# The last attention of a four-layer block: where its first scores, its variances and its squares are computed

## The diff under test

Scores of the first half of tile 0 are issued on TensorE among the query products, behind those of tiles 10 and 11. The variances are read and raised in three parts, tiles 0 to 7, 8 to 11 and 12 to 15, and the Exps of tiles 0, 8 and 12 wait for one part each. For the tiles from 8 on, VectorE adds the two halves of the squares, so that TensorE sums one half and not two; the squares of tiles 8 to 11 have a buffer of their own. The sums of the last pair stand behind the scores of tile 1, in another PSUM bank. ScalarE runs one small Exp ahead of the last query eviction.

```diff
+        q_sq2 = probs_t[:, :, :].rearrange("p s (j n) -> p s j n", j=2)
...
+        QV = ((0, 8), (8, 12), (12, NT))
...
-            upto(pool, "qkv.mean", 1)
-            TT(q_rms[:, :], q_var[:, :], consts[:, 0:1].to_broadcast([P, NT]), ALU.pow).then_inc(sem("qkv.rms"), 1)
+            for i, (t0, t1) in enumerate(QV):
+                upto(pool, "qkv.mean", i + 1)
+                TT(q_rms[:, t0:t1], q_var[:, t0:t1], consts[:, 0:1].to_broadcast([P, t1 - t0]), ALU.pow).then_inc(sem("qkv.rms"), 1)
...
                 def exp(t, c, u):
                     act.wait_ge(sem("att.subbed"), n0 + NC * t + c + 1)
+                    if A == 3 and c == 0 and t in (8, 12):
+                        upto(act, "qkv.rms", t // 4)
...
+            act.activation(kdec[:, 1:2], kdec[:, 0:1], ACT.Exp, scale=-1.0)
             query_out(NT - 2)
             upto(act, "qkv.rms", 1)
             attention(3)
...
-            def query_variance():
-                upto(dve, "qkv.sum", NT)
-                dve.tensor_scalar(q_var[:, :], bank(4, NT), HD / D, HD * RMS_EPS, ALU.mult, ALU.add).then_inc(sem("qkv.mean"), 1)
+            def query_variance(t0, t1):
+                upto(dve, "qkv.sum", t1)
+                dve.tensor_scalar(q_var[:, t0:t1], bank(7 if t0 >= 12 else 4, t1, t0), HD / D, HD * RMS_EPS, ALU.mult, ALU.add
+                                  ).then_inc(sem("qkv.mean"), 1)
...
                 if t >= 8:
-                    upto(dve, "qkv.sum", t - 6)
-                dve.tensor_tensor(q_sq[:, t // 2 % 4], q, q, ALU.mult).then_inc(sem("qkv.sq"), 2)
+                    if t >= 12:
+                        upto(dve, "qkv.sum", t - 6)
+                    sq = squares_of(t)
+                    seq(dve.tensor_tensor(sq, q, q, ALU.mult))
+                    dve.tensor_tensor(sq[:, 0], sq[:, 0], sq[:, 1], ALU.add).then_inc(sem("qkv.sq"), 2)
+                else:
+                    dve.tensor_tensor(squares_of(t), q, q, ALU.mult).then_inc(sem("qkv.sq"), 2)
...
-            for t in range(NT - 8, NT, 2):
-                query_squares(t)
+            first_maxima, first_subtract = softmax_steps(3)
+            query_squares(8)
+            query_variance(0, 8)
+            query_squares(10)
+            first_maxima(0, 0, 0)
+            query_squares(12)
+            first_subtract(0, 0, 0)
+            query_variance(8, 12)
+            query_squares(14)
+            query_variance(12, NT)
...
-                scores(0, 0, 0)
-                if A == 3:
-                    last_sums()
+                if A == 0:
+                    scores(0, 0, 0)
                 scores(0, 1, 0)
 
                 for t in range(NT):
                     u = t % 2
-                    if A == 3 and t == 0:
-                        upto(pe, "qkv.mean", 1)
                     if t + 1 < NT:
                         scores(t + 1, 0, 1 - u)
+                    if A == 3 and t == 0:
+                        query_sums(NT - 2)
+                        upto(pe, "qkv.mean", 2)
...
             def query_sums(t):
 
                 upto(pe, "qkv.sq", t + 2)
-                for u in range(2):
-                    for j in range(2):
-                        op = mm(ps[:, 4, t + u:t + u + 1], q_sq[:, t // 2 % 4, j, u * P:(u + 1) * P], ones8[:, 0:1], start=(j == 0),
-                                stop=(j == 1))
+                if t == 8:
+                    upto(pe, "qkv.mean", 1)
+                b, halves = (4, 2) if t < 8 else (4, 1) if t < 12 else (7, 1)
+                for u in range(2):
+                    for j in range(halves):
+                        op = mm(ps[:, b, t + u:t + u + 1], squares_of(t)[:, j, u * P:(u + 1) * P], ones8[:, 0:1], start=(j == 0),
+                                stop=(j == halves - 1))
                 op.then_inc(sem("qkv.sum"), 2)
...
                 queries(t)
                 if t >= 4:
                     query_sums(t - 4)
-            for t in range(NT - 4, NT - 2, 2):
-                query_sums(t)
-            attention(3, lambda: query_sums(NT - 2))
+                if t == 10:
+                    scores_of(3)(0, 0, 0)
+            query_sums(NT - 4)
+            upto(pe, "qkv.out", NT)
+            attention(3)
```

More of the change, by code:

```diff
@@ L353, in build, with squares_of @@
         ht_cols = ps[:, 3:5, :].rearrange("p b n -> p (b n)")
+        def squares_of(t):
+            return q_sq2[:, t // 2 % 2] if t in (8, 10) else q_sq[:, t // 2 % 4]
         def q_bank(t):
             return bank(2 + t // 2 % 2)
+        QV = ((0, 8), (8, 12), (12, NT))
         QT = 9
@@ L1232, in norm_rows, with softmax_steps @@
                                       ALU.subtract, ALU.mult).then_inc(sem("xn"), 1)
-            def query_variance():
-                upto(dve, "qkv.sum", NT)
-                dve.tensor_scalar(q_var[:, :], bank(4, NT), HD / D, HD * RMS_EPS, ALU.mult, ALU.add).then_inc(sem("qkv.mean"), 1)
-            def attention(A):
+            def query_variance(t0, t1):
+                upto(dve, "qkv.sum", t1)
+                dve.tensor_scalar(q_var[:, t0:t1], bank(7 if t0 >= 12 else 4, t1, t0), HD / D, HD * RMS_EPS, ALU.mult, ALU.add
+                                  ).then_inc(sem("qkv.mean"), 1)
+            def softmax_steps(A):
                 t0n = 0 if A == 0 else NT
                 n0 = NC * t0n
-                L = 0 if A == 0 else 6
-                rows = bank(7).rearrange("p (h v) -> p h v", v=HV)
                 def scores(c):
@@ L1259, in subtract, with attention @@
                                       ALU.subtract).then_inc(sem("att.subbed"), 1)
+                return row_maxima, subtract
+            def attention(A):
+                t0n = 0 if A == 0 else NT
+                L = 0 if A == 0 else 6
+                rows = bank(7).rearrange("p (h v) -> p h v", v=HV)
+                row_maxima, subtract = softmax_steps(A)
                 def denominators(t):
@@ L1287, in attention @@
                     dve.wait_ge(sem("front.tr"), NT)
-                row_maxima(0, 0, 0)
-                if A == 3:
[L1290 to L1293, removed]
+                    row_maxima(0, 0, 0)
+                    subtract(0, 0, 0)
                 def body(t0, first, last):
@@ L1772, in _, with scores_of @@
                 op.then_inc(sem("front.tr"), 1)
-            def attention(A, last_sums=None):
+            def scores_of(A):
                 t0n = 0 if A == 0 else NT
@@ L1792, in scores, with attention @@
                     op.then_inc(sem("att.scored"), 1)
+                return scores
+            def attention(A):
+                t0n = 0 if A == 0 else NT
+                n0 = NC * t0n
+                scores = scores_of(A)
                 def turn(t, c, u):
@@ L1816, in turn_rows @@
                     pe.wait_ge(sem("att.cols"), t0n + t + 1)
+                    if A == 3 and t == 0:
+                        upto(pe, "qkv.mean", 3)
                     if A == 0:
```

## What the kernel has to compute

```python
def rms_norm(x, g):
    return x * jax.lax.rsqrt(jnp.mean(x * x, axis=-1, keepdims=True) + EPS) * g

def attention(q, k, v, kv_mask=None):
    s = jnp.einsum('bqhd,bkhd->bhqk', q, k) * SCALE          # 16 heads of 16
    ...
    p = jax.nn.softmax(s, axis=-1)
    return jnp.einsum('bhqk,bkhd->bqhd', p, v)

x = layernorm(x)
q = rms_norm(x @ w_q.T + b_q, g_q)      # the mean of squares runs over all 256 columns
...
x = x_in + tanh(gate) * (attention(q, k_txt, v_txt, mask) @ w_o.T + b_o)
```

## Baseline

| | before |
|---|---|
| median of three runs | 888.29 us |
| lowest and highest run | 885.59 and 891.22 us |
| span of the profiled execution, first to last instruction | 886.0 us |
| mean granted TensorE clock | 0.922 |
| PE busy | 746.5 us (84%) |
| DVE busy | 587.8 us (66%) |
| ACT busy | 415.0 us (47%) |
| POOL busy | 354.7 us (40%) |

### Profiler output for the unedited kernel

One profiled execution on the slowest core, in us unless ns is written; L12 is line 12 of the kernel. 1 busy time (PEld: TensorE's weight loads), 2 busy tenths in 40 slices (PEclk: granted clock), 3 DMA queues, 4 the chain that ended last, 5 costly groups with the idle time before them and its releaser, 6 DMA issues.

```text
span 886.0 us, 15903 instructions
## 1 busy us (share of the span) xinstructions
PE 746.5 (84%) x4539; PEld 491.4 (55%) x4539; DVE 587.8 (66%) x1356; ACT 415.0 (47%) x904; POOL 354.7 (40%) x588
## 2 busy tenths in 40 slices
PE   3999795998785379898999969899998699999980
PEld 2455453554342156696788748466667365666650
DVE  5799797677775967874322365688887766444445
ACT  3466565666572013441377645576675133333320
POOL 6000453455446633237467652312122760433440
PEclk9999999999997579958999989899999899999995
DMA  6354309999205892044445354000004221223208
GB/s 211 118 156 156 98 13 279 309 294 312 63 1 217 328 319 70 20 201 150 144 146 153 94 166 141 22 20 21 18 1 156 97 89 48 85 85 89 77 34 284
DMA packets 90651, 117.00 MB, mean 132 GB/s; under 512 B 12437, under 2 KB 81208, under 8 KB 89290
## 3 DMA queue, kind: packets, MB, share of 16 engines
q1 hardware_dynamic: 83802, 99.15, 37.1%
q0 software_dynamic: 6768, 16.86, 5.3%
HBM read 55.04 MB, written 58.43 MB: 128 GB/s over the span
## 4 chain that ended last, share of the span: by engine, by line
PE 49%; DVE 16%; issue 10%; SPq 9%; ACT 7%; POOL 6%; DMA 3%; DVEq 0%; POOLq 0%; ACTq 0%
PE ps L2252 10%; SPq L403 7%; PE ps L2274 5%; PE ps L1799 4%; PE ps L2130 4%; POOL x_rows L607 3%; ACT work L847 2%; PE ps L1789 2%; ACT probs_t L853 2%; PE ps L2005 2%; PE ps L2148 2%; PE ps L2123 2%; PE ps L1834 2%; PE ps L1896 2%; PE ps L1810 1%
## 5 line engine op out<-in xcount | busy, mean ns | idle before, releaser
L853 ACT ACTIVATE probs_t<-ps 128x1024 f32<-128x1024 f32 x64 | 65.5, 1024 | 71.9 <-PE ps L1799 71.9
L1251 DVE TENSOR_REDUCE row_max<-ps 128x8 f32<-128x1024 f32 x64 | 77.5, 1211 | 15.5 <-PE ps L1789 15.4
L1104 ACT ACTIVATE ctx_cols<-ctx_cols 128x256 f32<-128x256 f32 x54 | 22.5, 417 | 119.4 <-DVE ctx_cols L1661 119.4
L1257 DVE TENSOR_TENSOR work<-ps,row_max 128x1024 f32<-128x1024 f32 x64 | 76.9, 1202 | 1.3
L1661 DVE TENSOR_TENSOR ctx_cols<-ps,ctx_rows 128x512 f32<-128x512 f32 x54 | 37.3, 691 | 59.9 <-PE ps L2252 59.7
L1799 PE MATMUL ps<-ident,work 128*128 128x128 f32 x512 | 71.3, 284 | 5.6 <-ACT work L847 4.4
L648 POOL DMA_INDIRECT y_rows<-ctx_cols,w2d x38 | 37.6, 990 | 85.4 <-DMA y_rows<-ctx_cols,w2d 47.1
L2252 PE MATMUL ps<-early,xt 128*128 x152 | 71.5, 593 | 0.0
L1799 PEld LDWEIGHTS ps<-ident,work 128*128 128x128 f32 x512 | 57.8, 144 | 20.9 <-ACT work L847 14.1
L2274 PE MATMUL ps<-early,ctx_cols 128*128 (+1 forms) x216 | 55.9, 382 | 5.6 <-ACT ctx_cols L1109 5.6
L2274 PEld LDWEIGHTS ps<-early,ctx_cols 128*128 128x128 f32 x216 | 40.6, 190 | 34.7 <-issue 24.6
(11 more groups left out here) (326 smaller groups left out, 1873.2 us busy)
## 6 DMA issues: line engine op xcount, KB each, us to landing
x_rows<-pad_row SPq DMA_DIRECT2D x1, 17415.0 KB, 68.0
work<-x_rows SPq DMA_DIRECT2D x77, 129.0 KB, 2.1
x_rows<-pad_row SPq DMA_DIRECT2D x1, 7740.0 KB, 35.8
x_rows<-pad_row SPq DMA_DIRECT2D x1, 7611.0 KB, 93.7
early<-in_w3st SPq DMA_DIRECT2D x8, 512.0 KB, 6.6
work<-y_rows SPq DMA_DIRECT2D x16, 256.0 KB, 2.9
early<-y_rows SPq DMA_DIRECT2D x8, 512.0 KB, 7.4
late<-in_w2u SPq DMA_DIRECT2D x1, 2304.0 KB, 8.6
```

Of the source, the lines that this page charges most:

```text
L853: act.activation(probs_t[:, :, :], ps[:, 4:6, :], ACT.Copy).then_inc(sem("att.evac"), 1)
L1251: dve.tensor_reduce(row_max[:, u, 8 * c:8 * c + 8], scores(c), AX.X, ALU.max).then_inc(sem("att.max"), 1)
L1257: dve.tensor_tensor(probs[:, u, c, :].rearrange("p (h k) -> p h k", k=P), scores(c), row_max[:, u, 8 * c:8 * c + 8].unsqueeze(2).to_broadc ...
```

## On the chip

Run time stayed within half a per cent, down by 0.39%.

The changed kernel took 885.71 us (median of 20 runs, 882.52 to 890.89), against 889.37 us for the kernel before in 20 runs beside it: a ratio of 0.9961, with a 95% interval of 0.9946 to 0.9976. By the ratio it is faster by about 3.5 us, some six tenths of the 6.0 us that were forecast. (The forecast of 882.3 us started from a kernel before at 888.3 us.)

The account below looks back on a forecast made before the run. TensorE was taken to set the pace up to the last query product, then a serial bridge into the attention. With 5.4 us from the bridge and about 0.6 us from the clock, 888.3 - 6.0 = 882.3 us; range 878.5 to 887.0 us.

Parts of the forecast that it names:

- The bridge gets shorter by 5.4 us: Between last query product and attention: first transpositions start near 552.9 us, not 558.29 us, as power, first maxima and subtraction leave.
- The hoisted scores push the last query product later by at most 1.13 us: On TensorE among the query products: the last one ends at about 549.2 us instead of 548.56 us, some sums being shorter.
- The strongest counter-case: Hoisted scores or the first variance's wait hold TensorE's in-order queue among the query products; the 5.4 us are lost: 889 us.
- The clock should fall less, worth about 0.6 us: Behind the first transpositions, clock 0.66 for 8.60 us before: less TensorE idle time keeps it higher, a cautious 0.6 us gain.
- The second transpositions come about as much sooner, not more: Tile 0's second half: VectorE waits for the last sums before its maxima, so the gain there stays about 5.4 us.
- The gain is carried to the end: Everything behind follows in a chain through TensorE, VectorE and ScalarE, so the whole 6.0 us reaches the kernel's end.

## Review

### Why the prediction missed the size

The change made the kernel faster by about 3.5 us (ratio 0.9961, interval 0.9946 to 0.9976; medians 889.37 and 885.71 us), where 6.0 us was forecast. The main cause of the gain is the one named: the power, the first maxima and the first subtraction left the serial bridge between the query products and the attention. With the maxima and the subtraction put back into it, the median gain was 1.3 us; with all three out and no wait for keys it was 5.2 us (the keys loaded earlier) and 6.1 us (the scores one pair of tiles later). The main cause of the shortfall is that the first scores, moved among the query products, had to wait there for their keys (1.25 and 1.14 us in two traces), in a queue that runs in order, and that TensorE's clock fell behind idle stretches. With these scores issued one pair of tiles later the wait was gone, and on the same chip the median fell from 884.82 to 882.19 us.

Below, all starts are measured from that of the query products of tiles 10 and 11. The first and second transpositions are those of the two halves of the attention's tile 0, the third those of tile 1; in the kernel before they start at 17.54, 22.46 and 26.13 us.

- **The bridge gets shorter by 5.4 us: right where the keys are in time.** The prediction's sum put the first transpositions at 552.9 - 540.75 = 12.15 us. With the key loads moved ahead of a 2 MB weight load they came at 12.22 us, and with the scores one pair later and the loads untouched at 11.77 us. In the two traces of the change itself it was 15.17 and 13.50 us.

- **"The hoisted scores push the last query product later by at most 1.13 us", to about 0.65 us later in the sum: this step failed.** The last query products came at 9.81 and 8.14 us, where it was 5.81 us before: 4.00 and 2.33 us later. With the keys loaded first it was 1.05 us later (6.86 - 5.81), so the scores' own length was sized well, and the term put at nothing was the wait for their keys. In the kernel before the same product, about 7 us later, found its keys there, which does not tell when they had come. In the changed kernel TensorE waited 1.25 and 1.14 us for them. The last of eight key loads of 16 KB was 5.68 us under way, issued behind a load of 2 MB that landed 10.7 us after its issue; with the keys loaded first it took 1.8 us. The trace of the kernel before held the answer: that load landed there at 3.7 us, and the hoisted scores, with nothing to hold them, come up at 2.6 us.

- **The strongest counter-case named this very wait, but at the wrong price.** It was to give the whole 5.4 us back. Set against the run with the keys loaded first, the change lost 4.33 us up to the transpositions of tile 1 in one trace (24.42 - 20.09) and 2.85 us in the other (22.94 - 20.09). So part of the gain stayed, and a forecast between the two cases would have been nearest.

- **"The clock should fall less, worth about 0.6 us": failed in part.** In the first trace of the change the granted clock went from 1.00 to 0.50 behind the wait, and the hoisted scores took 1.95 us and not 1.13 us; in the 8.60 us behind the first transpositions it was 0.80 in both traces, against 0.66 before and 1.00 in both runs in which the scores stood among the query products and did not wait (keys first, scores one pair later). An estimate from such stretches, one minus the clock times the length, is that the lower clock took about 3.4 us before and as much in the first trace, 1.7 us in the second and nothing in those two runs. So there was a clock gain where the scores did not wait; with the wait, half of it was left in one trace and none in the other. The Trainium skill, TensorE: Matmul & The Clock Gate, section What's actually happening, says that a monitor sets the clock by how busy TensorE has been of late. The traces agree in part: with the keys loaded first TensorE was busy 9.34 of the first 10.00 us, and the clock stayed at 1.00; in the change's first trace it was busy 8.28 us, at a mean clock of 0.83; but in its second, busy 8.39 us, the clock stayed at 1.00 there and fell only later.

- **"The second transpositions come about as much sooner, not more": right without the wait.** With the keys first they came 5.61 us sooner than before, against 5.32 us for the first ones. In the change it was 1.29 and 3.10 us. The reason given, VectorE waiting for the last sums ahead of the second half's maxima, holds: with that variance read later, the distance from first to second transpositions fell from 6.00 us to 3.22 us. That trace had nearly no wait for keys (0.18 us, of the weight load only), so against the 4.63 us with the keys loaded first the order alone is worth about 1.4 us.

- **The gain is carried to the end: borne out by the traces.** From the start of these query products to the end of the span, which leaves out all that varies ahead of them, the kernel before took 345.25 us (886.0 - 540.75). The change was shorter by 1.9 and 3.2 us, where its third transpositions came 1.71 and 3.19 us sooner; with the keys first it was 6.3 us (6.04), with the scores one pair later 6.6 us (6.49), with the third variance read later 7.3 us (7.20), and with the first scores put back behind the last query product 0.85 us (0.99). Only the kernel before with its keys loaded first came 0.96 us sooner at the third transpositions and 0.3 us later at the end. The medians fit more loosely: 5.2 us with the keys first (887.55 to 882.35), 6.1 us with the scores one pair later (888.31 to 882.19), but 4.5 us with the third variance later (887.55 to 883.01).

Three things stay open. What shifts the start of this stage by up to 6.6 us between executions (539.34 to 545.91 us) lies ahead of the stage; it is why one span says little here. With the keys first, the last of the eight loads was not only 1.8 us under way and not 5.68 us, it was also issued about 4 us ahead of the query products and not 1.8 us. Each of the two differences (3.9 and 2.2 us) is more than the 1.25 us waited, so the runs do not tell them apart. And what decides whether a short idle stretch takes the clock down is not shown.

### What to carry to other kernels

When an instruction is hoisted, look up not only what it costs and what waits for it, but when each of its operands arrives: that it does not wait in its old place shows only that they arrive before then. The trace of the kernel before has the landing of each load, to be set against the new place beforehand. On an engine that runs in order such a wait holds up everything behind it, and on TensorE it costs more than its length once the clock falls: here a wait of 1.25 us with the clock down made the last query products 2.95 us later than with the keys there (9.81 - 6.86), and one of 1.14 us with the clock still up 1.28 us (8.14 - 6.86). A small load needed soon belongs ahead of a large one needed late on the same queue, or the consumer one step further on, which here was a change of one number.

### What the runs showed of the hardware

The power on GpSimd over 128 partitions took 2.91 us in one instruction for 16 columns, 1.65 us for 8, and 1.39 and 1.01 us for 4, so splitting it into three costs more in all (4.05 us) but takes most of it off the path. An idle stretch of 1.92 us on TensorE, ahead of the scores of tile 1's second half, left the clock at 1.00 where the query products had run without a wait (scores of 1.13 us with the keys loaded first), and took it to 0.50 where they had waited 1.14 us some 12 us earlier (scores of 1.92 us). The same gap thus had two prices, in two traces each (1.13 and 1.13 us without an earlier wait, 1.92 and 2.08 us with one). That the earlier wait decides is not shown: with the first scores behind the last query product, a gap of 1.72 us took the clock to 0.50 with no wait for keys ahead of it.
